# Attention with an exact top 128: the row maximum inside the second key product, scores kept for three units, two copies and one mask on ScalarE

## The edit

The negative maximum becomes two extra rows (high and low part) of the low query operand, met by two rows of ones in a second copy of the high keys, so that the chunk's second key product carries it. The product of the low keys with the low queries is left out. Scores are kept for three units, marks for four. ScalarE copies the maxima and the output out of PSUM and masks the last tile of a unit into bf16 with a ReLU; `unit` is negated for it. The turn of maxima has three matmuls instead of one. The order of work on every engine is changed.

```diff
-        scores = sb("scores", [P, SLOTS, N])
+        scores = sb("scores", [P, KEPT_RING * UNIT, N])      # KEPT_RING = 3
+        keys_one = sb("keys_one", [D + 2, 2, N], F32R)
+        steep_marks = sb("steep_marks", [P, 2, N], BF16)
 SyncE window
-   load_head, load_queries(q_rows), load_queries(q_cols), store_out
+   load_queries(q_rows), load_queries(q_cols), load_head, store_out
 GpSimd window(k)
-   start_search(k+1), move_threshold(k, 0), all_reduce(k-2), place_ranks(k-1), move_threshold(k, 1)
+   start_search(k+1), all_reduce(k-2), place_ranks(k-1), move_threshold(k, 1), move_threshold(k+1, 0)
 TensorE turned_scores(u, p)
+                pe.wait_ge(last_masked.sem, upto(last_masked, u, 1, 0, turn))
                 for c in range(2):
-                    for part in range(2):
-                        nc.tensor.matmul(out[:, 0:UQ], keys[:, head, chunk], q_cols[:, u % 2, part], start=part == 0, stop=False)
-                    for j in range(UNIT):
+                    nc.tensor.matmul(out[:, 0:UQ], keys[:, head, chunk], q_cols[:, u % 2, 0], start=True, stop=False)
+                    for j in range(NEAR_TILES):              # NEAR_TILES = 2
                         nc.tensor.matmul(out[:, j * P:(j + 1) * P], marks[...], unit8[:], start=False, stop=False)
-                    last = nc.tensor.matmul(out[:, 0:UQ], ones[:], shift[:, u % 2], start=False, stop=True)
+                    nc.tensor.matmul(out[:, NEAR_TILES * P:UQ], steep_marks[:, u % 2, chunk], minus_unit[:], start=False, stop=False)
+                    last = nc.tensor.matmul(out[:, 0:UQ], keys_one[:, head, chunk], q_cols[0:D + 2, u % 2, 1], start=False, stop=True)
 TensorE turn_maxima(u)
-                    pe.wait_ge(shift_made.sem, upto(shift_made, u - 1, 1, 0, turn))
-                    nc.tensor.matmul(ps_s[0:2 * UNIT, 0, UQ:512], neg_max[:, u % RING], unit[:])
+                    pe.wait_ge(kept.sem, ...)                # all six halves of unit u+2
+                    for j in range(UNIT):
+                        last = nc.tensor.matmul(ps_s[0:2, j, UQ:512], neg_max[:, u % RING, j], unit[:])
 TensorE window(k), with the nine pairs p of unit k-2
-   score(k+1, 4) before p 0; score(k+1, 5) and the maxima of k-1 before p 1; score(k+2, 0..3) after p 2, 5, 6, 8
+   score(k+1, 3), (k+1, 4), (k+1, 5) after p 0, 1, 2; maxima of k-1 after p 4; score(k+2, 0..2) after p 5, 7, 8
 ScalarE
+            def mask_last(u, turn):
+                act.wait_ge(settled.sem, upto(settled, u, 1, 0, turn))
+                act.wait_ge(turned.sem, upto(turned, u - 2, CHUNK_PAIRS, CHUNK_PAIRS - 1, turn))
+                wait_apart(act)
+                nc.scalar.activation(steep_marks[:, u % 2], scores[:, u % KEPT_RING * UNIT + NEAR_TILES], ACT.Relu,
+                                     bias=steep_kth[:, u % 2:u % 2 + 1], scale=-STEEP).then_inc(last_masked.sem, 1)
             def window(k, turn):
-                tiles = [(u, r, j) for u, r in ((k, 0), (k - 1, 2), (k, 1)) for j in range(UNIT)]
+                tiles = [(u, r, j) for u, r in ((k, 1), (k + 1, 0), (k, 2)) for j in range(UNIT)]
                 for i, (u, r, j) in enumerate(tiles):
                     if there(u, turn):
                         count_tile(u, r, j, turn)
-                    if there(k - 3, turn):
-                        exp_pair(k - 3, p, turn)
+                    if i == 0 and there(k - 3, turn):
+                        exp_pair(k - 3, CHUNK_PAIRS - 1, turn)
+                    if i == 0 and there(k - 2, turn):
+                        mask_last(k - 2, turn)
+                    if i == 1 and there(k - 3, turn):
+                        move_out(k - 3, turn)
+                    if i > 0 and there(k - 2, turn):
+                        exp_pair(k - 2, i - 1, turn)
+                    if i == 2 * UNIT and there(k - 1, turn):
+                        make_shift(k - 1, turn)
 VectorE window(k): keeps are of unit k+1, lower and largest of k-1, settle and masks of k-2
-   keep 0, lower 0, keep 1, largest 0, keep 2, settle, mask 0, 1, 2, keep 3, move_out, lower 1, keep 4,
-   largest 1, keep 5, make_shift, lower 2, largest 2, merge, judge, negate_maxima
+   lower 0, largest 0, settle, steep_kth, mask 0, keep 0, mask 1, keep 1, keep 2, lower 1, keep 3,
+   largest 1, keep 4, lower 2, keep 5, negate_maxima, largest 2, merge, judge
```

More of the change, by code:

```diff
@@ L453 @@
 MASKED = -16384.0
+STEEP = 2.0 ** 80
+NEAR_TILES = UNIT - 1
 CHUNK_PAIRS = TILES // 2
-SCORES_AFTER = (2, 5, 6, 8)
+SCORES_HERE = {0: 3, 1: 4, 2: 5}
+MAXIMA_AT = 4
+SCORES_NEXT = {5: 0, 7: 1, 8: 2}
 def attend(nc, t, first_t, span):
@@ L522, in attend @@
         pool_set = sem("pool_set")
-        keys_loaded = [stream(f"keys_loaded{i}", 0, 32) for i in range(2)]
+        keys_loaded = [stream(f"keys_loaded{i}", 0, 48) for i in range(2)]
         vals_loaded = [stream(f"vals_loaded{i}", 0, 16) for i in range(2)]
         rows_loaded = [stream(f"rows_loaded{i}", 0, 64) for i in range(2)]
-        cols_loaded = [stream(f"cols_loaded{i}", 0, 64) for i in range(2)]
+        cols_loaded = [stream(f"cols_loaded{i}", 0, 48) for i in range(2)]
         scored = stream("scored", 1)
@@ L609, in load_queries @@
                 cols = u % UNITS_PER_HEAD * UQ
-                for part, name in enumerate(("q_hi", "q_lo")):
-                    for copy in range(2):
+                for part, copy, name in ((0, 0, "q_hi"), (0, 1, "q_hi"), (1, 0, "q_lo"), (1, 1, "q_lo")):
+                    if buf is q_rows or part == 0 or copy == 0:
                         sp.dma_start(buf[copy * D:(copy + 1) * D, u % 2, part].bitcast(F32),
@@ L628, in window @@
                     load_queries(q_cols, cols_loaded, k - 1, turn)
+                if (k + 4) % UNITS_PER_HEAD == 0 and there(k + 4, turn):
+                    sp.wait_ge(summed.sem, upto(summed, k - 3, CHUNK_PAIRS, CHUNK_PAIRS - 1, turn))
+                    load_head((k + 4) // UNITS_PER_HEAD, turn)
                 if there(k - 3, turn):
@@ L645, in _ @@
             nc.gpsimd.memset(unit[:], 0.0).then_inc(pool_set, 1)
-            nc.gpsimd.memset(own_tile[:], 0.0).then_inc(pool_set, 1)
-            pool.wait_ge(pool_set, 2)
+            pool.wait_ge(pool_set, 1)
             nc.gpsimd.affine_select(out=unit[:], in_=unit[:], compare_op=ALU.not_equal, fill=1.0, base=0,
                                     pattern=[[-1, P]], channel_multiplier=1).then_inc(pool_set, 1)
[L651 to L654, removed]
             nc.gpsimd.memset(minus_one[:], -1.0)
-            pool.wait_ge(pool_set, 5)
+            pool.wait_ge(pool_set, 2)
             nc.gpsimd.iota(ranks[:], pattern=[[0, UNIT], [1, DEPTH]], base=0, channel_multiplier=0,
@@ L764, in turn_maxima @@
                     pe.wait_ge(neg_made.sem, upto(neg_made, u, 1, 0, turn))
-                    pe.wait_ge(shift_made.sem, upto(shift_made, u - 1, 1, 0, turn))
-                    nc.tensor.matmul(ps_s[0:2 * UNIT, 0, UQ:512], neg_max[:, u % RING].bitcast(F32), unit[:], start=True, stop=True).then_inc(neg_turned.sem, 1)
+                    pe.wait_ge(kept.sem, upto(kept, min(u + 2, UNITS - 1) if turn is None else u + 2, 2 * UNIT, 2 * UNIT - 1, turn))
+                    for j in range(UNIT):
+                        last = nc.tensor.matmul(ps_s[0:2, j, UQ:512], neg_max[:, u % RING, j].bitcast(F32), unit[:], start=True, stop=True)
+                    last.then_inc(neg_turned.sem, 1)
             def window(k, turn):
-                next_unit, after = there(k + 1, turn), there(k + 2, turn)
-                if next_unit:
-                    score(k + 1, 4, turn)
                 for p in range(CHUNK_PAIRS):
[L773 to L777, removed]
                     if there(k - 2, turn):
@@ L781, in window @@
                             weighted(k - 2, p - 1, turn)
-                    if p in SCORES_AFTER and after:
-                        score(k + 2, SCORES_AFTER.index(p), turn)
+                    if p in SCORES_HERE and there(k + 1, turn):
+                        score(k + 1, SCORES_HERE[p], turn)
+                    if p == MAXIMA_AT:
+                        turn_maxima(k - 1, turn)
+                    if p in SCORES_NEXT and there(k + 2, turn):
+                        score(k + 2, SCORES_NEXT[p], turn)
                 if there(k - 2, turn):
@@ L801, in count_tile @@
                     wait_apart(act)
-                slot = u % RING * UNIT + j
-                nc.scalar.activation(marks[:, slot], scores[:, slot], ACT.Sign, bias=now[:, u % RING, j, 0:1], scale=-1.0,
+                nc.scalar.activation(marks[:, u % RING * UNIT + j], scores[:, u % KEPT_RING * UNIT + j], ACT.Sign, bias=now[:, u % RING, j, 0:1], scale=-1.0,
                                      accum_out=count[:, u % RING, j:j + 1], saturate=False).then_inc(counted[r].sem, 1)
@@ L824, in _ @@
             own = Own(own_dve)
-            for st in (kept, shift_made, masked, out_moved):
+            for st in (kept, shift_made, masked, last_masked, out_moved):
```

(50 more changed lines are left out.)

59 lines of the change are left out of this document (27 added, 32 removed).

## The program it belongs to

```python
q, k, v = heads(conv1x1(x, Wq, bq)), heads(conv1x1(x, Wk, bk)), heads(conv1x1(x, Wv, bv))
scores = einsum('bhnd,bhmd->bhnm', q, k) * 64 ** -0.5      # 2 x 8 heads, 2304 x 2304
kth = top_k(scores, 128)[0][..., -1:]
attn = softmax(where(scores >= kth, scores, lowest), axis=-1)
o = einsum('bhnm,bhmd->bhnd', attn, v)
o = conv1x1(o, Wo, bo) + x
h1 = relu(batchnorm(conv1x1(o, W1, b1)))
return batchnorm(conv1x1(h1, W2, b2)) + o                  # x: 2 x 512 x 48 x 48, float32
```

## The kernel as it stood

| what | value |
|---|---|
| median of 3 runs | 5041.11 us |
| profiled execution, its own time | 5039.3 us |
| its span | 5037.6 us |
| busy, share of the span: PE, DVE, ACT, POOL | 89%, 76%, 58%, 26% |
| `shift` multiplied out of PSUM on DVE (L856) | 541 ns, x96 |
| output copied out of PSUM on DVE (L1029) | 548 ns, x96, starts 579.0 to 3983.2 us |
| mask on DVE (L1033), 128x2304 | 1419 ns, x288 |
| product of ones and `shift` on PE (L748) | 422 ns, x1728 |
| PE idle before scores (L728) in 1000 to 3400 us, until queries arrive | 8.4 us |

### Its profile

The page is one execution under the profiler, slowest core; times in us unless marked ns, Lnnn a source line. Parts: engine busy times, 40 slices in busy tenths (PEclk is TensorE's granted clock), DMA queues, the critical chain, the costliest instruction groups (busy, mean ns, idle before and its releaser), DMA issues. The chain is left out here.

```text
span 5037.6 us, 82707 instructions
## 1 busy us (share of the span) xinstructions
PE 4485.7 (89%) x24852; PEld 3424.1 (68%) x24852; DVE 3849.6 (76%) x7326; ACT 2933.5 (58%) x3142; POOL 1321.0 (26%) x3069
## 2 busy tenths in 40 slices
PE   8996799999979999999779799997999779998997
PEld 7883566666656666666556566665666569998997
DVE  5555899989989989999888899888999453334545
ACT  2222777777767777777667677776777224542002
POOL 0001343434323433333223243332343130000000
PEclk9996899999989999999999899999999989999998
DMA  5441101101111010111101010110100272225334
GB/s 176 157 144 45 28 25 41 44 23 43 29 34 40 28 39 27 43 40 29 35 22 40 23 43 20 47 39 21 43 26 19 81 225 85 104 106 180 94 95 169
DMA packets 259871, 321.70 MB, mean 64 GB/s; under 512 B 107216, under 2 KB 244784, under 8 KB 255216
## 3 DMA queue, kind: packets, MB, share of 16 engines
q1 hardware_dynamic: 247568, 286.83, 19.8%
q0 software_dynamic: 4832, 19.40, 1.2%
q10 hardware_dynamic: 6912, 9.44, 0.5%
HBM read 202.04 MB, written 113.54 MB: 63 GB/s over the span
## 5 line engine op out<-in xcount | busy, mean ns | idle before, releaser
L803 ACT ACTIVATE marks<-scores,now 128x2304 fp8e5<-128x2304 f32 x864 | 1909.6, 2210 | 58.8 <-DVE scores L840 41.1
L758 PE MATMUL ps_o<-probs,vals 128*65 128x384 f32 x3456 | 1254.6, 486 | 0.2 <-ACT probs L810 0.2
L810 ACT ACTIVATE probs<-ps_t 128x768 f32<-128x768 f32 x864 | 696.3, 806 | 926.9 <-PE ps_t L748 926.3
L728 PE MATMUL ps_s<-keys,q_rows 128*128 128x384 f32 x3456 | 855.7, 384 | 259.8 <-DVE scores L840 223.4
L743 PE MATMUL ps_t<-q_cols,keys 128*128 128x384 f32 x3456 | 1009.2, 373 | 0.0
L728 PEld LDWEIGHTS ps_s<-keys,q_rows 128*128 128x128 f32 x3456 | 628.4, 195 | 476.4 <-DVE scores L840 293.6
L840 DVE TENSOR_SCALAR_CACHE_REDUCE scores<-ps_s 128x1152 f32<-128x1152 f32 x576 | 776.3, 1348 | 158.3 <-PE ps_s L728 135.8
L875 DVE MAX8 segment_top<-low 128x8 f32<-128x576 f32 x1152 | 787.7, 745 | 12.9 <-DVE low L868 3.3
L868 DVE SCALAR_TENSOR_TENSOR low<-marks,scores 128x2304 f32<-128x2304 fp8e5 x288 | 732.7, 2544 | 0.7 <-ACT marks L803 0.7
L748 PE MATMUL ps_t<-shift,ones 128*128 128x384 f32 x1728 | 729.5, 422 | 0.0
L743 PEld LDWEIGHTS ps_t<-q_cols,keys 128*128 128x128 f32 x3456 | 641.7, 191 | 127.0 <-issue 73.9
(11 more groups left out here) (235 smaller groups left out, 6063.8 us busy)
## 6 DMA issues: line engine op xcount, KB each, us to landing
scratch_h<-h SPq DMA_DIRECT2D x16, 2304.0 KB, 7.6
h_raw<-scratch_h SPq DMA_DIRECT2D x192, 192.0 KB, 2.4
q_rows<-scratch_q_hi SPq DMA_DIRECT2D x192, 96.0 KB, 2.4
q_rows<-scratch_q_lo SPq DMA_DIRECT2D x192, 96.0 KB, 2.5
q_cols<-scratch_q_hi SPq DMA_DIRECT2D x192, 96.0 KB, 2.4
q_cols<-scratch_q_lo SPq DMA_DIRECT2D x192, 96.0 KB, 2.4
x_raw<-in_x POOLq DMA_DIRECT2D x12, 768.0 KB, 5.4
scratch_q_hi<-part_hi SPq DMA_DIRECT2D x48, 192.0 KB, 1.9
```

Of the source, the lines that this page charges most:

```text
L728: last = nc.tensor.matmul(ps_s[:, c, 0:UQ], q_rows[:, u % 2, part, j * P:(j + 1) * P], keys[:, u // UNITS_PER_HEAD % 2, (h * 3 + c) * UQ:( ...
L758: last = nc.tensor.matmul(ps_o[0:D + 1, 0:UQ], vals[:, head, 2 * p + c], probs[:, (u * CHUNK_PAIRS + p) % 2, c], start=p == 0 and c == 0, ...
L803: nc.scalar.activation(marks[:, slot], scores[:, slot], ACT.Sign, bias=now[:, u % RING, j, 0:1], scale=-1.0, accum_out=count[:, u % RING, ...
L810: nc.scalar.activation(probs[:, n], ps_t[n][:, :, 0:UQ], ACT.Exp, scale=1.0 / RANGE).then_inc(exped.sem, 1)
```

## On the chip

Run time went up by 10.1%.

The changed kernel takes 5548.35 us, the median of 4 runs (5544.84 to 5551.54), against 5040.47 us for the kernel before (now the median of 4 runs): 1.1008 times as long, with a 95% interval of 1.0989 to 1.1027. The profiled execution took 5546.62 us, its span is 5544.9 us.

A forecast was written before the change was run, and what follows sets the result against it. VectorE's ordered chain was taken as the bound, TensorE right behind. Per window -2.2 + 1.5 = -0.7 us, times 96 is -67 us, and perhaps 8 us more from query loading: 4966 us, range 4860 to 5060.

The forecast's parts named there:

- The 2.13 us before the masks stay: VectorE, each attention window: its standstill before the masks, for reading the verdict and branching, stays at 2.13 us.
- The 1.5 us of new standstill before the third half of scores: VectorE, each attention window: 1.5 us of new waiting, as the third half is kept right behind the second.
- perhaps: TensorE, after the second half leaves PSUM: a chunk pair perhaps runs ahead of the new score's 1.32 us.
- The savings: Each attention window: VectorE -2.2 us; TensorE -3.4 us (0.19 us a chunk), with about 0.8 us given back.
- the terms (25.6, 2.2 and 1 us): ScalarE, each window: a full-width mask (2.2 us) and two copies (about 1 us) raise 26 to about 30 us.
- The strongest way to the other side: Attention windows: ScalarE's mask closes a ring 1.5 us a window late, ending near 5110 us; slower by over 0.2%: chance 0.21.
- the wrong ring: Attention windows: verdict, ScalarE's mask, exponentials and counts might close later than VectorE's chain, by 1.5 us over the saving.
- Loading queries ahead of a head's keys: At a head's start: loading queries before the keys may give 8 us more.

## Afterwards

### Why the prediction was wrong

The prediction was 4966 us with a range up to 5060; the kernel took 5548. Each window VectorE judges whether the threshold of every row was found, GpSimd sums that verdict over the partitions, and VectorE reads the sum, branches (it repairs the few tiles that have rows left) and masks. The main cause: the new order gives VectorE too little to do while GpSimd sums. VectorE waited 1.9 us for that sum in the whole run before and 413.6 us after. With the sum alone put earlier in GpSimd's order, nothing left out, the idle time before the masks fell from 418.9 to 110.8 us. The kernel then took 5409.8 us, 139 us less and not 308, because ScalarE now waited 842 us for a threshold that GpSimd moved too late. With the sum replaced by a constant the changed kernel took 5014.5 us, 534 us less; there the repairs (94 us of VectorE's work) and GpSimd's idle time around the sum are gone too.

Of the 582 us between forecast and measurement, VectorE's rows give 311 to the standstill before the masks, which I had left as it was; 195 to the standstill before the halves of scores that it moves out of PSUM (339 for 144 predicted); 37 to saved work (174 for 211); and 25 to a standstill before `low`, the first step of the search for a tile's largest values, which was no term at all. That is 568 in all.

**"The 2.13 us before the masks stay" was the main step that failed.** I took the standstill of VectorE before its masks for a fixed price of reading and branching. That price is there in both kernels: from VectorE's read of the verdict to its next work it was 3.4 us before (2027.2 to 2030.63) and 3.6 us after (2015.3 to 2018.93). But the read needs the sum. The sum and the read in one window, first before, then after:

```profile
L700 POOL PARTITION_ALL_REDUCE all_verdict<-verdict x1: 1272/1272/1272, 2022.0 to 2022.0; - x1
L1016 DVEq TENSOR_LOAD <-all_verdict x1: 304/304/304, 2027.2 to 2027.2; - x1
```

```profile
L702 POOL PARTITION_ALL_REDUCE all_verdict<-verdict x1: 442/442/442, 2014.8 to 2014.8; - x1
L1038 DVEq TENSOR_LOAD <-all_verdict x1: 303/303/303, 2015.3 to 2015.3; - x1
```

After the change the judgement is done at 2008.95, the sum at 2015.22, the masks begin at 2019: 10 us, of which `lower` and `largest` (one tile's search for its largest values, `low` and `segment_top` in the rows) cover 5.4. Before, the judgement was done at 2018.57 and the masks began at 2030.63; in those 12 us stood negating the maxima, three kept halves (scores moved out of PSUM), a `lower` and a `largest`, and the sum was ready 4 us before the read. GpSimd's own order had a part too: before, it came free 2.6 us ahead of the judgement and the sum was done 4.7 us behind it; after, it came free 0.2 us ahead, and the sum was done 6.3 us behind. The three kept halves had to move behind the masks because the scores are kept for three units: a half is now written where the unit being masked lies. I read that in the diff and costed it only as a missing neighbour for one half.

**The 1.5 us of new standstill before the third half of scores was mis-sized.** The idle time before the kept halves grew by 339 us, 3.5 us a window, against 1.5 predicted. It is mostly a loss of its own: with the sum replaced by a constant it was still 435 us, for 158 in the kernel before. Two things were left out. In TensorE's order the products of a pair of key chunks and a weighting (the product with the values) stand between the second and the third half; I wrote "perhaps" and gave them no time. With the pair put before the second half, and the third half behind the last weighting, the kernel took 5408 us, 140 us less. And while VectorE stands before its masks and then clears the first half, TensorE is idle for 7.5 us, after which its granted clock is 0.50, the lower level of 1.2 GHz, in the stretch from 2019 to 2028 us; a half of scores took 2.29 us for 1.32 there. With that idle time filled by matmuls with zero weights the kernel took 5421 us, 128 us less. The late verdict is only a part of this idle time: with the sum replaced by a constant one of them was 3.75 us, and the half behind it still took 2.29. Whether the 140 and the 128 us add up was not tried. The Trainium skill, in "TensorE: Matmul & The Clock Gate", section "HAM oscillation — how this bites in real kernels", describes the same for waits on a DMA: after each such wait TensorE starts its next work at half the clock. The trace agrees, for a wait on VectorE (0.50).

**The savings were nearly right.** I had put VectorE's at 2.2 us a window (two copies and a mask less) and that of a chunk on TensorE at 0.19 us. VectorE's busy time fell by 174 us, 1.8 us a window; a chunk went from 0.77 to 0.59 us. The new order with the old operations took 5904 us and had 49 us more of VectorE's busy time than the kernel before; against it the changed operations save 223 us, 2.3 us a window. They were bought with an order that by itself costs 864 us, of which the changed kernel gets 356 back. For ScalarE the terms (25.6, 2.2 and 1 us) make 28.8 us a window, not 30; by its busy time (1696 of 2400 us, at 41.1 us a window) it was 29.0.

**The strongest way to the other side had the wrong ring.** I named ScalarE's mask. With the third mask put back on VectorE the kernel took 5532.6 us, 16 us less. The ring that closed late was VectorE's judgement, GpSimd's sum, VectorE's read and masks. The 5110 us of that rival are also 1.5 us a window over the forecast (4966 + 144); over the kernel before, as it was worded, it would be 5185.

**Loading queries ahead of a head's keys** (8 us forecast) took 8.5 us off TensorE's idle time until queries arrive, 27.1 to 18.6 us in the whole run. That it gave the kernel any time is not shown, since TensorE was not full.

What stays open: the two orders that each saved about 140 us did not add up. With the sum earlier on GpSimd and the chunk pair moved on TensorE as well the kernel took 5693 us, since the last exponentials waited for a threshold that GpSimd moved too late. With one more `lower` and `largest` put before VectorE's read, to cover the sum, it took 5671 us: the idle time before the masks fell by 169 us, but `low` waited 325 us for ScalarE's counts. Whether some order on three units of scores keeps the 356 us is not shown. Keeping the scores for four units together with the changed products was not tried.

### What to carry to other kernels

Before work is moved across a wait, write down when the awaited value is asked for, when it is ready, and what stands in between on the waiting engine: a wait that reads 2 us may be one of 12 us with 10 us of work in it, and a smaller ring of buffers can take that work away. A saving of busy time counts only while that engine is full; here every engine was below 80% in attention after the change, and the order of work decided. Change one engine's order at a time: two orders that each made this kernel about 140 us faster made it 145 us slower together.

### What the hardware showed that I had not expected

GpSimd's sum over the partitions is recorded as 0.44 us in the changed kernel, but its neighbours in GpSimd's timeline show more:

```profile
2008.57 0.20 POOL L673 COPY now<-first_t 128x3 f32 x1
2014.78 0.44 POOL L702 PARTITION_ALL_REDUCE all_verdict<-verdict  x1 [6.01 <-ACT marks L803]
2022.31 1.00 POOL L690 TENSOR_SCALAR rank<-count 128x3 f32<-128x3 f32 x1 [7.09 <-issue]
```

There are 6.01 us before it, when GpSimd is free and the judgement is done (2008.95), and 7.09 us after it before the next operation. So one sum holds GpSimd for about 13.5 us of a window. The Trainium skill, in "GPSIMD Engine Reference", section "2.1 Instruction dispatch", says that the first call of a freshly loaded function pays about 6 us of loading its code, with no instruction to show for it. The trace agrees in size (6.01 us), but here they are paid in every window, and that they are a loading of code is not shown.

The kernel with the sum put earlier in GpSimd's order shows more of both:

```profile
L706 POOL PARTITION_ALL_REDUCE all_verdict<-verdict x96: 445/2667/2759, 532.4 to 4315.9; - x96
```

```profile
2039.03 0.19 POOL L590 TENSOR_SCALAR now<-count 128x3 f32<-128x3 f32 x1 [6.84 <-issue]
```

There GpSimd was already waiting for the judgement. In one window it was done at 2031.53, and the sum started at 2031.74 and ended at 2032.19: the 6 us can run during a wait. In most windows the sum is recorded as 2.67 us and so ends 2.9 us behind the judgement, still less than 6.3. The idle time behind the sum stays, 6.84 us, though another operation follows. With the sum replaced by memsets these two follow the operation before them without a gap, and the idle time behind them (4.81 us before `rank` in one window) ends with ScalarE's counts, for which `rank` waits.

A standstill of 7.5 us on TensorE cost more than itself: the granted clock fell during it (0.82 on average from 2016 to 2019 us, 0.50 from 2019 on) and was still 0.50 up to 2028 us, while TensorE worked without a pause from 2022 us on.
